# Loads of 125 partitions in two transfers, context loads spread out, and a shorter norm chain of the keys

## The diff under test

Every transfer of 125 partitions of context or values becomes two, of 112 and 13. In memory attention a partition now holds four neighbouring context rows as one run of 4 KB instead of rows 125 apart of 1 KB each; the exponential reads its scores with a stride of four so that the probabilities come in the same order. The ctxT loads are issued for two sequences in the opening stage, two in the first norm, and four among the first context loads. The wait for the mask moves behind the first score products. In the grouped attention the norm's scale is folded into the key weight (times sqrt(128)) and epsilon into a 129th column of the squares, so that the sum goes straight to the power; the own scores, the last value chunks and the first scores of a batch are put in another order.

```diff
+LONG = 112
+def load_context(core, sp, t):
+    for b in range(2 * t, 2 * t + 2):
+        for k in range(KC):
+            sp.dma_start(core.cT[:, k, b * M:(b + 1) * M],
+                         core.dram["ctxT"][k * 128:(k + 1) * 128, b * M:(b + 1) * M]).then_inc(core.cT_loaded[t], 16)
...
@@ stage_start
-            for b in range(B):
-                for k in range(KC):
-                    sp.dma_start(core.cT[:, k, b * M:(b + 1) * M],
-                                 dram["ctxT"][k * 128:(k + 1) * 128, b * M:(b + 1) * M])\
-                      .then_inc(core.cT_loaded[b // 2], 16)
+            load_context(core, sp, 0)
...
@@ stage_norm
+        @block.sync
+        def _(sp):
+            if first:
+                load_context(core, sp, 1)
...
@@ stage_memory_attention
-                sp.dma_start(cN[:, b % 4, :, :], dram["ctx"][b].rearrange("(c p) d -> p c d", p=CH))\
-                  .then_inc(core.cN_loaded[b % 4].sem, 16)
+                src = dram["ctx"][b].rearrange("(n p c) d -> p n (c d)", n=NB, p=CH)
+                dst = cN[:, b % 4, :, :].rearrange("p (n c) d -> p n (c d)", n=NB)
+                for p in (slice(0, LONG), slice(LONG, CH)):
+                    sp.dma_start(dst[p], src[p]).then_inc(core.cN_loaded[b % 4].sem, 16)
+                if first and b in (1, 3):
+                    load_context(core, sp, 2 + b // 2)
...
-                act.activation(probs[:, t % 2, :].rearrange("p (n w) -> p n w", n=NB), ps[:, t % 2, :, 0:W],
+                act.activation(probs[:, t % 2, :].rearrange("q (n c p) -> q n c p", n=NB, p=CH),
+                               ps[:, t % 2, :, 0:W].rearrange("q n (p c) -> q n c p", p=CH),
                                ACT.Exp, bias=nmax[:, t:t + 1], scale=scale,
                                accum_out=zsum[:, t:t + 1]).then_inc(sig["ma_exp"].sem, 1)
...
-                if t == 0:
-                    pe.wait_ge(sig["mask_ready"].sem, sig["mask_ready"].at(2))
...
+                    if t == 0 and n == 0:
+                        pe.wait_ge(sig["mask_ready"].sem, sig["mask_ready"].at(2))
                     for j in range(2):
                         last = pe.matmul(ps[SLOT * j:SLOT * (j + 1), t % 2, n, 0:W], sel[:, 2 * t + j, :],
...
@@ stage_keys
-                sp.dma_start(dram["v_rows"][:, q * QC:(q + 1) * QC, :], kv[:, q % 2, :, D:2 * D])\
-                  .then_inc(stored_v[q % 2].sem, 16)
+                for p in (slice(0, LONG), slice(LONG, CH)):
+                    sp.dma_start(dram["v_rows"][p, q * QC:(q + 1) * QC, :], kv[p, q % 2, :, D:2 * D])\
+                      .then_inc(stored_v[q % 2].sem, 16)
...
@@ stage_quantised_attention
-                    sp.dma_start(vst[0:CH, j, :, :], dram["v_rows"][:, j * n:(j + 1) * n, 32 * pair:32 * pair + 32])\
-                      .then_inc(vload[j], 16)
+                    for p in (slice(0, LONG), slice(LONG, CH)):
+                        sp.dma_start(vst[p, j, :, :], dram["v_rows"][p, j * n:(j + 1) * n, 32 * pair:32 * pair + 32])\
+                          .then_inc(vload[j], 16)
...
@@ stage_grouped_attention
-        kn = sb("kn", [CH, 2, KG, HDG], F32)
+        kn = sb("kn", [CH, 2, KG, HDG + 1], F32)
         sq = kn
...
+            dve.tensor_scalar(kw[:, :], kw[:, :], HDG ** 0.5, None, ALU.mult).then_inc(sem["ga_const"], 1)
+            dve.memset(sq[:, :, :, HDG:HDG + 1], RMS_EPS * HDG).then_inc(sem["ga_const"], 1)
...
                     dve.tensor_reduce(ss[:, c % 2, :], sq[:, c % 2, :, :], AX.X, ALU.add).then_inc(sem["ga_summed"], 1)
-                    wait(dve, "ga_summed", n + 1)
-                    dve.tensor_scalar(var[:, c % 2, :], ss[:, c % 2, :], 1.0 / HDG, RMS_EPS, ALU.mult, ALU.add)\
-                       .then_inc(sem["ga_var"], 1)
                     if c >= 1:
                         k_out(b, c - 1)
-                    if c == 8:
-                        own_top(b)
...
+                own_top(b)
                 k_out(b, NCH - 1)
...
-                    wait(pool, "ga_var", NCH * b + c + 1)
-                    pool.tensor_tensor(rstd[:, c % 2, :], var[:, c % 2, :], core.halfneg[0:CH, 0:KG], ALU.pow)\
+                    wait(pool, "ga_summed", NCH * b + c + 1)
+                    pool.tensor_tensor(rstd[:, c % 2, :], ss[:, c % 2, :], core.halfneg[0:CH, 0:KG], ALU.pow)\
                         .then_inc(sem["ga_rstd"], 1)
...
-                        wait(pe, "ga_v_out", NCH * (b + 1) - 2)
+                        wait(pe, "ga_v_out", NCH * (b + 1) - 3 + u)
...
-                    if c == 6:
+                    if c == NCH - 2:
                         own_scores(b)
                     turn_keys(b, c - 1)
+                make(b, NCH - 2, 1)
                 turn_keys(b, NCH - 1)
-                scores(b, 0)
-                make(b, NCH - 2, 1)
+                scores(b, 0, (0, 1))
+                make(b, NCH - 1, 1)
+                scores(b, 0, (2,))
                 scores(b, 1)
-                make(b, NCH - 1, 1)
...
-                exps(b, 0)
-                v_out(b, NCH - 2)
-                v_out(b, NCH - 1)
+                v_out(b, NCH - 2)
+                k_hi(b, NCH - 1)
+                v_out(b, NCH - 1)
+                exps(b, 0)
```

More of the change, by code:

```diff
@@ L121, in stage_start, with stage_norm @@
     zeroed.close(3)
-def stage_norm(core):
+def stage_norm(core, first=False):
     nc = core.nc
@@ L289, in _ @@
                     b = 2 * t + j
-                    pe.wait_ge(core.cN_loaded[b % 4].sem, core.cN_loaded[b % 4].at(16 * (b // 4 + 1)))
+                    pe.wait_ge(core.cN_loaded[b % 4].sem, core.cN_loaded[b % 4].at(32 * (b // 4 + 1)))
                 if t >= 2:
@@ L310, in stage_memory_attention @@
     for s in core.cN_loaded:
-        s.close(32)
+        s.close(64)
 def spread(ap, axis, n):
@@ L671, in _ @@
                 if q >= 2:
-                    sp.wait_ge(stored_v[q % 2].sem, stored_v[q % 2].at(16 * (q // 2)))
-                sp.dma_start(dram["v_rows"][:, q * QC:(q + 1) * QC, :], kv[:, q % 2, :, D:2 * D])\
-                  .then_inc(stored_v[q % 2].sem, 16)
+                    sp.wait_ge(stored_v[q % 2].sem, stored_v[q % 2].at(32 * (q // 2)))
+                for p in (slice(0, LONG), slice(LONG, CH)):
+                    sp.dma_start(dram["v_rows"][p, q * QC:(q + 1) * QC, :], kv[p, q % 2, :, D:2 * D])\
+                      .then_inc(stored_v[q % 2].sem, 16)
                 if q == 3:
@@ L683, in _ @@
             for j in range(2):
-                sp.wait_ge(stored_v[j].sem, stored_v[j].at(16 * (NG // 2)))
+                sp.wait_ge(stored_v[j].sem, stored_v[j].at(32 * (NG // 2)))
                 sp.wait_ge(stored_k[j].sem, stored_k[j].at(64 * (NG // 2)))
@@ L767, in copy @@
                 if c == 0 and q >= 2:
-                    act.wait_ge(stored_v[q % 2].sem, stored_v[q % 2].at(16 * (q // 2)))
+                    act.wait_ge(stored_v[q % 2].sem, stored_v[q % 2].at(32 * (q // 2)))
                     act.wait_ge(sig["kv_v_read"].sem, sig["kv_v_read"].at(q - 1))
@@ L832, in stage_keys @@
     for j in range(2):
-        stored_v[j].close(16 * (NG // 2))
+        stored_v[j].close(32 * (NG // 2))
         stored_k[j].close(64 * (NG // 2))
@@ L1114, in values @@
                 wait(pool, "qa_vscale", 2)
-                pool.wait_ge(vload[j], 16 * (pair + 1))
+                pool.wait_ge(vload[j], 32 * (pair + 1))
                 wait(pool, "qa_pv", QUADS * 2 * (pair - 1))
@@ L1497, in stage_grouped_attention @@
     nc, dram = core.nc, core.dram
-    names = ("ga_const", "ga_loaded", "ga_ct0", "ga_ct1", "ga_vself", "ga_made", "ga_v_made", "ga_squared", "ga_summed", "ga_var",
+    names = ("ga_const", "ga_loaded", "ga_ct0", "ga_ct1", "ga_vself", "ga_made", "ga_v_made", "ga_squared", "ga_summed",
              "ga_rstd", "ga_normed", "ga_turned_k", "ga_k_out", "ga_k_hi", "ga_k_lo", "ga_ct_hi", "ga_ct_lo", "ga_own_hi", "ga_v_out",
@@ L1518, in stage_grouped_attention @@
         ss = sb("ss", [CH, 2, KG], F32)
-        var = sb("var", [CH, 2, KG], F32)
         rstd = sb("rstd", [CH, 2, KG], F32)
-        kn = sb("kn", [CH, 2, KG, HDG], F32)
+        kn = sb("kn", [CH, 2, KG, HDG + 1], F32)
         sq = kn
@@ L1606, in _ @@
             pe.wait_ge(sem["ga_loaded"], 64)
-            pe.wait_ge(sem["ga_const"], 6)
+            pe.wait_ge(sem["ga_const"], 8)
             def make(b, c, i):
@@ L1631, in turn_keys @@
                 for h in range(KG):
-                    last = pe.transpose(ps[:, c % 2, 2, h * 128:h * 128 + CH], kn[:, c % 2, h, :],
+                    last = pe.transpose(ps[:, c % 2, 2, h * 128:h * 128 + CH], kn[:, c % 2, h, 0:HDG],
                                         core.ident[0:CH, 0:CH])
@@ L1649, in own_scores, with scores @@
                 last.then_inc(sem["ga_own_scored"], 1)
-            def scores(b, u):
+            def scores(b, u, banks=range(NB)):
                 m = UNITS * b + u
-                for n in range(NB):
+                for n in banks:
```

(16 more changed lines are left out.)

## The program it belongs to

```python
# layers 0 and 2 (M = 1500 context rows for each sequence)
scores = einsum('bsd,bmd->bsm', layernorm(x), ctx) / sqrt(256)
attn = softmax(where(mask[:, None, :], scores, -1e30))
x = x + where(any(mask), einsum('bsm,bmd->bsd', attn, ctx), 0)

# layer 4: 16 heads of 16, all sequences attend to all 12000 rows
k, v = split(ctx @ Wkv + bkv)        # fake-quantised, as q and the attention are
x = x + softmax(q @ k.T) @ v @ Wp + bp

# layer 6: 16 query heads and 4 key heads of 128
k_ctx, v_ctx = ctx @ wk_ctx, ctx @ wv_ctx
k_ctx = k_ctx * rsqrt(mean(k_ctx ** 2, -1) + 1e-6) * k_norm_w
x = x + softmax(q @ [k_ctx, k_own].T / sqrt(128) + causal) @ [v_ctx, v_own] @ wo
```

## The kernel as it stood

| what | value |
|---|---|
| median of 3 runs | 2980.07 us (2978.57 to 2983.44) |
| the profiled execution, its own time | 2978.41 us |
| its span in the profile | 2976.3 us |
| TensorE busy | 2484.6 us (83%) |
| VectorE, ScalarE, GpSimd busy | 1903.1, 1328.9, 1053.9 us |
| DMA: bytes, packets | 179.70 MB, 199798 |

### One profiled run, no edit

The page is one execution under the profiler, slowest core; times in us unless marked ns, Lnnn a source line. Parts: engine busy times, 40 slices in busy tenths (PEclk is TensorE's granted clock), DMA queues, the critical chain, the costliest instruction groups (busy, mean ns, idle before and its releaser), DMA issues. The chain is left out here.

```text
span 2976.3 us, 40913 instructions
## 1 busy us (share of the span) xinstructions
PE 2484.6 (83%) x15033; PEld 1566.3 (53%) x15033; DVE 1903.1 (64%) x3282; ACT 1328.9 (45%) x1854; POOL 1053.9 (35%) x673
## 2 busy tenths in 40 slices
PE   3455697995799999999999994768899889989779
PEld 1223485773444444444444432347777777767657
DVE  1131335996788888888888834666766756766533
ACT  0010122451077777777777780334444444444311
POOL 0000001662166767767677680121330231132000
PEclk9767798996599999999999996879999999999979
DMA  6313121557633333433334001010000000000012
GB/s 227 110 46 112 64 85 40 178 196 169 96 52 56 56 59 50 67 57 55 59 53 62 29 23 68 12 51 6 18 23 12 10 22 17 10 17 12 29 36 72
DMA packets 199798, 179.70 MB, mean 60 GB/s; under 512 B 109560, under 2 KB 185895, under 8 KB 196302
## 3 DMA queue, kind: packets, MB, share of 16 engines
q1 hardware_dynamic: 199642, 177.61, 25.5%
HBM read 134.58 MB, written 42.42 MB: 59 GB/s over the span
## 5 line engine op out<-in xcount | busy, mean ns | idle before, releaser
L1260 DVE TENSOR_REDUCE qa_rmax<-qa_pa 128x1 f32<-128x500 f32 x1344 | 822.5, 670 | 151.7 <-PE qa_pa L1162 149.6
L1304 ACT ACTIVATE qa_e<-qa_pb,qa_lnb 125x896 f32<-125x896 f32 x768 | 731.5, 1005 | 227.7 <-PE qa_pb L1194 226.6
L1132 POOL CAST qa_r<-qa_e 125x1792 f16<-125x1792 f32 x384 | 646.2, 1687 | 326.1 <-ACT qa_e L1304 324.7
L1162 PE MATMUL qa_pa<-k_operand,q_operand 48*128 48x500 f32 x1536 | 535.4, 456 | 55.3 <-DMA k_operand<-k_dram 31.6
L1162 PEld LDWEIGHTS qa_pa<-k_operand,q_operand 48*128 48x128 f32 x1536 | 257.5, 196 | 360.0 <-DVE qa_rmax L1260 300.4
L1194 PE MATMUL qa_pb<-q_operand,k_operand 50*125 50x448 f32 x1536 | 398.4, 407 | 13.9 <-DMA q_operand<-qa_rowm 9.5
L1206 PE MATMUL qa_pv<-qa_e,qa_ones 125*32 125x448 f32 x3072 | 369.0, 552 | 0.9 <-POOL qa_r L1132 0.9
L1621 PE MATMUL ga_ps<-ga_w,ga_ctp 128*125 128x512 f32 x1152 | 305.3, 412 | 12.1 <-DVE ga_ctp L1748 11.6
L1596 POOL TENSOR_TENSOR ga_rstd<-ga_var,halfneg 125x4 f32<-125x4 f32 x96 | 96.6, 1007 | 607.3 <-DVE ga_var L1802 607.3
L1621 PEld LDWEIGHTS ga_ps<-ga_w,ga_ctp 128*125 128x125 f32 x1152 | 213.0, 192 | 63.8 <-issue 17.2
L156 POOL TENSOR_TENSOR ln_rstd<-ln_ve,halfneg 128x4 f32<-128x4 f32 x8 | 8.1, 1016 | 644.5 <-DVE ln_ve L145 644.5
(11 more groups left out here) (375 smaller groups left out, 3293.6 us busy)
## 6 DMA issues: line engine op xcount, KB each, us to landing
k_operand<-k_dram SPq DMA_DIRECT2D x192, 187.5 KB, 7.0
k_dram<-kv_kT SPq DMA_DIRECT2D x96, 250.0 KB, 3.5
ctxT<-in_ctxT SPq DMA_DIRECT2D x16, 750.0 KB, 14.2
m0cN<-in_ctx SPq DMA_DIRECT2D x8, 1500.0 KB
m1cN<-in_ctx SPq DMA_DIRECT2D x8, 1500.0 KB
v_dram<-kv_kv SPq DMA_DIRECT2D x24, 500.0 KB
qa_vst<-v_dram SPq DMA_DIRECT2D x16, 750.0 KB
ga_ct<-in_ctxT SPq DMA_DIRECT2D x32, 375.0 KB, 3.2
```

The source lines that it names most:

```text
L1132: pool.tensor_copy(r[:, at:at + 4, :], e[:, at:at + 4, :]).then_inc(sem["qa_rounded"], 1)
L1162: last = pe.matmul(pa[:, SLOTS[n % 3], 0:SEG], qop[p:p + PART, hd % QBUF, at:at + 128], kop[p:p + PART, hd % KBUF, u * SEG:(u + 1) * SEG], ...
L1260: dve.tensor_reduce(rmax[:, h // 2 % 2, t, col:col + 1], pa[:, SLOTS[n % 3], 0:SEG], AX.X, ALU.max)\
L1304: act.activation(e[:, at:at + 2, :], pb[0:CH, bank:bank + 2, 0:TQ], ACT.Exp, bias=lnb[0:CH, :])\
```

## Forecast, written ahead of the run

The prediction took ctx loads to bound TensorE in both memory attention passes; 47.5 + 48.1 + 15 (opening) + 25 (grouped attention) = 135.6 us gave about 2844 us, range 2805 to 2885 us.

## Timing with the edit

New time over old: 0.9476, so faster.

The changed kernel took 2827.74 us (median of 4, 2826.91 to 2834.0) against 2980.17 us for the kernel before; the ratio is 0.9476, 95% interval 0.9458 to 0.9494. That lies inside the predicted range, 16 us under the predicted 2844 us. The profiled execution took 2834.0 us, its span is 2831.9 us.

The account below looks back on a forecast made before the run.

Parts of the forecast that it names:

- the 5 from the profile alone: Memory attention: ctx alone streams at 0.34 busy, 111 GB/s, read as about 5 of 16 engines on a 125-partition transfer.
- The two memory attentions, forecast at 47.5 + 48.1 us: First and second memory attention: splitting ctx loads removes nearly all TensorE load waits, 47.5 us and 48.1 us.
- The step by which the 3 MB of a block would take 7 to 10 us: Memory attention: with 112 and 13 partitions a block's 3 MB takes 7 to 10 us instead of 27, under its TensorE work.
- The opening, forecast at 15 us: Opening stage: deferring three quarters of ctxT loads ends it sooner; of the first norm's 24.1 us wait, 15 us gained.
- a few microseconds for the strided exponential: Memory attention: slower, strided exponentials cost a few microseconds, set against the gain from shorter value transfers.
- The values, forecast at a few microseconds and cancelled: Handover to quantised attention: shorter value stores and loads gain a few microseconds, set against the slower exponentials.
- The grouped attention, forecast at 25 us: Grouped attention: one chain link fewer and filled idle tails save half of TensorE's 48.8 us wait for normed keys, 25 us.

## Afterwards

### Why the prediction was right, and which of its terms were not

**The cause.** The main cause of the 152 us is that a transfer of 125 partitions runs on about 5 of the 16 DMA engines, and one of 112 on all of them. With only the context (ctx) loads of the two memory attentions put back into transfers of 125, the kernel took 2918.35 us instead of 2827.74; the first memory attention got 48.1 us longer and the second 40.0 us, and the share of their time in which the DMA engines were busy fell from 0.98 to 0.32. These 88 us and the 30 us that the same split brought for the values (below) are most of the gain. With the loads split into 124 and 1 the share was 0.26, each memory attention about 77 us longer than in the changed kernel, and the whole time that of the kernel before (2989.19 us, ratio 1.002). So it is neither the splitting nor the number of transfers in flight. The numbers of engines are worked out from the shares (0.32 to 0.34 of 16 is 5.1 to 5.4, 0.26 is 4.2); no trace here names the engines of a transfer. The Trainium skill, page "DMA: Bandwidth & Descriptors", section "Why a DMA increments its semaphore by 16 and not by 1", says that the engines of a transfer are the largest number up to 16 that divides the slowest dimensions of both sides; by that rule 125 gives 5, 124 gives 4 and 112 gives 16. The trace agrees: 0.32 to 0.34, 0.26 and 0.98 busy. The forecast read the 5 from the profile alone, from 0.34 busy at 111 GB/s, and that step was right.

**The two memory attentions, forecast at 47.5 + 48.1 us.** The forecast took TensorE's waits for ctx loads and its idle time before the last block as what would go. Measured between stage ends: 38.3 us in the first and 54.0 us in the second. The step by which the 3 MB of a block would take 7 to 10 us was wrong: the engines were busy all the time but moved 220 GB/s, so 14 us. It did not hurt the second, since a block's work on TensorE is about as long and only 4.3 us of waiting stayed. There 48.0 us of waits went, 4.2 us of them for the mask; the other 6 us are not divided, though the granted clock rose from 0.79 to 0.95 in the loading stretch, with TensorE idle less. In the first, where ctxT passes too, 14.3 us of waiting for ctx stayed and 3.3 us for ctxT were new, while the wait for the mask fell from 14.0 to 6.2 us.

**The opening, forecast at 15 us.** The forecast had the first norm start earlier because most loads of the transposed context (ctxT) were put off, and counted this as gain. The first norm did start 11.6 us earlier. But with all ctxT loads issued at the start again the first memory attention ended 6.1 us sooner in the trace and the whole took 2826.12 us, ratio 0.9473, the same as the changed kernel's 0.9476. What failed is taking an earlier start as an earlier end: with all ctxT loads first, TensorE started later but then ran through the loading time without a wait for ctx, and with the loads spread out it started sooner and waited 14.3 us. The 24.6 MB of this stage must pass either way.

**The runs of 4 KB** had no term in the forecast. With runs of 1 KB put back, the memory attentions got 6.2 and 2.7 us longer. The forecast did fear a few microseconds for the strided exponential that comes with them: it took 1512 instead of 1510 ns, so this cost doesn't exist.

**The values, forecast at a few microseconds and cancelled.** The forecast set what shorter value stores and loads would bring against the slower exponentials, and so left both out of its sum. This is the term that it had most wrong. With the value stores and loads alone put back into single transfers, the kernel took 2860.74 us, ratio 0.9588 instead of 0.9476: 18.1 us longer in key making and 10.0 us in the quantised attention's scores. Before, ScalarE's copies waited 17.4 us for value stores and TensorE 8.4 us for the copies; and SyncE issued the first row of maxima 11.2 us after it was ready, for which TensorE waited 9.5 us. All of this stood in the trace of the kernel before; only the two waits of TensorE name it on the page of the profile.

**The grouped attention, forecast at 25 us.** The forecast counted half of the 48.8 us for which TensorE waited for normed keys, for one step fewer between a made and a normed chunk of keys and for work moved into the idle tail of each sequence. Measured: 16.1 us. The shorter chain brought 6.8 us, the new order 9 to 12 us (with the order alone put back the stretch took 773.8 us, against 761.5 to 764.9 with it). The wait for normed keys halved, 48.8 to 22.8 us, as forecast; but the value chunk that fills the tail no longer covers the first exponential, so that the transposes now wait 23.9 us for scaled probabilities, 3.4 before. Counting a filled gap without the gap left behind was the fault.

In sum, 135.6 us were forecast and 144.5 us came in the profiles: 25.5 us more in the stretches with values (13.4 + 1.7 + 10.4), less 9 us in the grouped attention, 7 us net in the memory attentions and the opening (103.9 against 110.6) and 1 us elsewhere. The mechanism was right and brought most of the gain; that the total came within 16 us is in part luck, since misses of 25 us and 17 us had opposite signs.

### What to carry to other kernels

Compare the DMA share with the rate while one kind of transfer runs alone: 0.34 busy and a waiting engine means that the transfer is not shared by all engines, and its partition count is the first thing to look at; here 112 + 13 instead of 125 was worth 88 us in the two memory attentions, and 124 + 1 cost as much as the whole change gained. Look for the same shape in every stage, also where the wait is named for ScalarE or stands in a queue's issue times; here that was worth another 30 us. Where loads bound a stage, as in the first memory attention, issuing them in another order or starting sooner moved nothing; and work moved into a gap opened one where it came from.

### What was not expected of the hardware

- Engines on 112 and 13 partitions were slower each. At a share of 0.32, about five engines (125 partitions, runs of 4 KB), they moved 129 GB/s, 26 GB/s each; sixteen, all busy, moved 220 GB/s, 14 GB/s each; on ctxT, with 128 partitions and runs of 6 KB, 420 GB/s, 26 each. More than three times the engines gave 1.7 times the rate. The transfers of 13 partitions were in flight with those of 112, and no run separates the two. The Trainium skill, page "SBUF — State Buffer", section "Door 1: The DMA port swizzle", says that DMA reaches the on-chip memory through 16 ports, each of which serves eight fixed partitions in two groups of four. With 112 partitions dealt out as 7 to an engine, engines would share ports; that would fit, but no run here tests it.
- With 125 partitions runs of 4 KB instead of 1 KB gave 129 instead of 111 GB/s; with 112 and 13, 220 instead of 202.
- With its value transfers in one piece key making took 191.3 us, 4.7 us more than in the kernel before, which has the same value transfers there (the run's add 32 to their semaphore at once, the kernel before's 16). Why is open.
